# Silu from tanh, with sum and product on VectorE, in a fused attention, Mamba and feed-forward kernel

**Profile.** How to read it: one execution, slowest core, us unless ns; L and a number is a source line. 1 busy time by engine, 2 the same in 40 slices (tenths; PEclk the granted TensorE clock), 3 DMA queues, 4 the chain that set the end, 5 groups by cost and what they waited for, 6 DMA issues and landing times.

```text
span 1376.6 us, 23668 instructions
## 1 busy us (share of the span) xinstructions
PE 1161.3 (84%) x8757; PEld 550.2 (40%) x8770; DVE 1040.0 (76%) x1886; ACT 946.3 (69%) x1970; POOL 561.0 (41%) x292
## 2 busy tenths in 40 slices
PE   4389999999988999989888999989989999863553
PEld 3234444544534444434434434444433434342121
DVE  5677878777569998786669999686559998824975
ACT  3237777777878888565878888565878886745422
POOL 1431100121218999210319999210309997001630
PEclk9669999999999999898989999898989999986896
DMA  5376555545444656244435555243434654010210
GB/s 182 82 101 96 99 94 100 100 80 120 77 80 101 120 113 120 42 80 99 69 74 102 121 111 119 45 77 93 70 65 95 105 92 61 1 40 20 62 42 8
DMA packets 67283, 115.57 MB, mean 84 GB/s; under 512 B 17952, under 2 KB 44448, under 8 KB 60128
## 3 DMA queue, kind: packets, MB, share of 16 engines
q1 hardware_dynamic: 67168, 114.06, 43.8%
HBM read 59.33 MB, written 1.18 MB: 44 GB/s over the span
## 4 chain that ended last, share of the span: by engine, by line
PE 47%; DVE 19%; POOL 12%; ACT 11%; issue 7%; DMA 2%; SPq 1%; POOLq 0%; DVEq 0%
PE ps_s L621 12%; PE ps_o L633 11%; PE ps_m L609 9%; DVE mx L1071 5%; POOL xc L1034 4%; ACT prob L809 3%; PE misc L653 3%; POOL hs L1027 2%; PE misc L661 2%; DVE hs L1245 2%; DVE wbuf L1245 2%; PE misc L708 2%; POOL wbuf L1027 2%; POOL wbuf L971 1%; POOL xbuf L971 1%
## 5 line engine op out<-in xcount | busy, mean ns | idle before, releaser
L1071 DVE TENSOR_REDUCE mx<-ps_m 128x1 f32<-128x512 f32 x1024 | 663.7, 683 | 217.1 <-PE ps_m L609 213.6
L809 ACT ACTIVATE prob<-ps_s 128x512 f32<-128x512 f32 x1024 | 579.6, 598 | 242.8 <-PE ps_s L621 238.8
L621 PE MATMUL ps_s<-qp,kp 98*128 98x256 bf16 x2048 | 405.4, 280 | 43.7 <-ACT prob L809 41.1
L609 PE MATMUL ps_m<-kp,qp 96*128 96x512 bf16 x1024 | 403.4, 395 | 30.0 <-DMA qp<-qpart 19.1
L633 PE MATMUL ps_o<-prob,v_all 128*17 128x256 f32 x4096 | 328.1, 393 | 0.1
L621 PEld LDWEIGHTS ps_s<-qp,kp 98*128 98x128 bf16 x2048 | 155.0, 99 | 361.8 <-ACT prob L809 248.1
L997 POOL TENSOR_TENSOR kpart<-krest,kpart 128x512 bf16<-128x512 f32 x59 | 69.6, 1180 | 241.1 <-ACT kpart L841 207.9
L990 POOL TENSOR_TENSOR krest<-krest,kpart 128x512 f32<-128x512 f32 x28 | 32.4, 1157 | 302.3 <-ACT kpart L832 302.3
L633 PEld LDWEIGHTS ps_o<-prob,v_all 128*17 128x17 f32 x4096 | 68.2, 96 | 164.0 <-issue 141.9
L971 POOL TENSOR_TENSOR xbuf<-u_s,bc 128x1024 f32<-128x1024 f32 x32 | 78.8, 2464 | 128.9 <-DVE u_s L1219 107.0
L609 PEld LDWEIGHTS ps_m<-kp,qp 96*128 96x128 bf16 x1024 | 101.2, 99 | 75.1 <-DVE mx L1071 36.5
(11 more groups left out here) (171 smaller groups left out, 1146.2 us busy)
## 6 DMA issues: line engine op xcount, KB each, us to landing
kp<-kpart SPq DMA_DIRECT2D x384, 128.0 KB, 3.3
ctx_c<-in_ctxT SPq DMA_DIRECT2D x120, 256.0 KB, 3.2
bc<-bc_scratch SPq DMA_DIRECT2D x128, 128.0 KB, 3.5
qp<-qpart SPq DMA_DIRECT2D x384, 8.0 KB, 3.2
wbuf<-in_winT SPq DMA_DIRECT2D x4, 1024.0 KB, 7.9
x_next<-in_x SPq DMA_DIRECT2D x8, 256.0 KB, 3.6
kp<-in_wgT SPq DMA_DIRECT2D x1, 1024.0 KB, 7.6
kp<-in_wuT SPq DMA_DIRECT2D x1, 1024.0 KB, 9.6
```

Source lines behind the costliest of these rows:

```text
L609: mm(ps_m[:, U % 3, :], qp[0:SROWS, slot, t * P:(t + 1) * P], kp[0:SROWS, slot, c * 512:(c + 1) * 512], start=True, stop=True).then_inc(s_ ...
L621: last = mm(ps_s[:, i % 2, j * NQ:(j + 1) * NQ], kp[0:MROWS, slot, k * P:(k + 1) * P], qp[0:MROWS, slot, :], start=True, stop=True)
L809: f(prob[:, T % 2, half * 512:(half + 1) * 512], ps_s[:, i % 2, :], ACT.Exp).then_inc(s_exp, 1)
L1071: v.tensor_reduce(mx[:, head % 2, u // NC, u % NC:u % NC + 1], ps_m[:, U % 3, :], AX_X, ALU.max).then_inc(s_red, 1)
```

**Timings so far.**

- median of 3 runs: 1373.68 us (1373.29 to 1375.56)
- profiled execution, its own time: 1378.38 us
- its span: 1376.6 us
- TensorE matmul busy: 1161.3 us (84%)
- VectorE busy: 1040.0 us (76%)
- ScalarE busy: 946.3 us (69%)
- GpSimd busy: 561.0 us (41%)
- mean granted TensorE clock: 0.926

**Task.**

```python
x = x + xattn(layernorm(x), ctx)        # 16 heads of 16, 4096 keys, softmax
# Mamba block on layernorm(x), d_inner 512, 16 states:
xp, z = split(x @ in_proj_w.T)
xc = causal_conv4(xp) + conv_b
xa = silu(xc)
dl, Bm, Cm = split(xa @ x_proj_w.T)
delta = softplus(dl @ dt_proj_w.T + dt_proj_b)
h = exp(delta * A) * h + (delta * xa) * Bm      # a scan over the positions
y = (sum over states of h * Cm + D * xa) * silu(z)
x = x + y @ out_proj_w.T
x = x + ffn(layernorm(x))               # activations of 8 bits, ternary weights
```

**Change tried.** In the passes (b other than AFTER) Silu(x) is made as x * (0.5 * tanh(x / 2) + 0.5). Tanh is on ScalarE, in a table set that has the exponential too; the scaled sum and the product are on VectorE. The tanh of xc goes to `delta`, that of zs to `dBu`, both unused at that time. The set is loaded at step (2, 4), the tanhs are at (2, 5) and (2, 6), the set with the logarithm is loaded again at (3, 0). xproj stays at (2, 7). The last batch's blocks keep Silu.

```diff
-        job(2, 5, "silu")
+        job(2, 4, "silu_set")
+        job(2, 5, "silu", 0)
+        job(2, 6, "silu_mul", 0)
+        job(2, 6, "silu", 1)
+        job(2, 7, "silu_mul", 1)
+        job(3, 0, "silu_back")
...
+        silu_of = ((xc, delta), (zs, dBu))
...
 # ScalarE
-                if kind == "silu":
+                if kind == "silu_set" and b != AFTER:
+                    nc.scalar.preload_act_table_set("exp_and_others")
+                if kind == "silu_back" and b != AFTER:
+                    nc.scalar.preload_act_table_set("natural_log_exp_and_others")
+                if kind == "silu" and b != AFTER:
+                    src, tmp = silu_of[what[1]]
+                    act.wait_ge(s_conv, nth_mix(b, 3, 3))
+                    if what[1]:
+                        free_wait(act, b, ("in", 3))
+                    f(tmp[:, :, :], src[:, :, :], ACT.Tanh, scale=0.5).then_inc(s_tanh[what[1]], 1)
+                if kind == "silu" and b == AFTER and what[1] == 0:
                     act.wait_ge(s_conv, nth_mix(b, 3, 3))
                     f(xc[:, :, :], xc[:, :, :], ACT.Silu).then_inc(s_silu, 1)
                     free_wait(act, b, ("in", 3))
                     f(zs[:, :, :], zs[:, :, :], ACT.Silu).then_inc(s_silu, 1)
                     nc.scalar.preload_act_table_set("natural_log_exp_and_others")
...
 # GpSimd
                 if kind == "start_y":
                     pool.wait_ge(s_du, nth_mix(b, 2, 2))
+                    pool.wait_ge(s_silu, nth_mix(b, 2, 2))
...
 # VectorE
+                if kind == "silu_mul" and b != AFTER:
+                    src, tmp = silu_of[what[1]]
+                    dve.wait_ge(s_tanh[what[1]], nth_mix(b, 1, 1))
+                    link(v.tensor_scalar(tmp[:, :, :], tmp[:, :, :], 0.5, 0.5, ALU.mult, ALU.add))
+                    v.tensor_tensor(src[:, :, :], src[:, :, :], tmp[:, :, :], ALU.mult).then_inc(s_silu, 1)
```

More of the change, by code:

```diff
@@ L413, in build @@
         s_silu = sem("silu_ready")
+        s_tanh = [sem("tanh_of_half_x_ready"), sem("tanh_of_half_z_ready")]
         s_nabs = sem("minus_abs_ready")
```

**Outcome.** Faster: a run takes 0.81% less time than it did.

| | before | after |
|---|---|---|
| median, us | 1373.79 (10 runs) | 1361.51 (10 runs) |
| ratio after / before | | 0.9919, 95% interval 0.989 to 0.9948 |
| profiled execution's span, us | 1376.6 | 1356.8 |
| its granted clock, mean | 0.926 | 0.939 |

By the ratio the kernel is faster by 0.81%, 11.1 us of 1373.7 (7.1 to 15.1 by the interval). The ratio and its interval are taken from the runs and are not the quotient of the two medians, which lie 12.3 us apart. The two profiled executions stand 19.8 us apart, more than the medians, so the spans alone are a poor guide and the stretch of the change has to be measured by itself. In the experiments the kernel before has 26 runs with a median of 1371.38 us.

What follows compares the result with a forecast made beforehand. The prediction took ScalarE alone to limit the passes around the change. A gain of 1.8 us a pass, 2 us with extras, times three passes gave 6 us and a forecast of 1368 us, range 1362 to 1373.5.

Steps and rivals of the forecast that it cites:

- ScalarE's block alone limits the passes there: Around the change in all three passes: ScalarE held 4.6 us in one piece, TensorE stands 3.17 us, granted clock 0.72.
- nothing of ScalarE's work is removed: Two loads of 1.28 us and two activations of about 1.0 us stay, dealt out over four steps, each piece hidden.
- VectorE needs 2.1 us for x on the path: VectorE's two operations for x before xproj, each pass: 427 ns doubled plus 1.23 us, 2.1 us in all.
- VectorE starts on x only 0.9 us behind the tanh: First pass: tanh of x ends near 381.6; VectorE, its maxima first, starts near 382.5 and ends near 384.6.
- xproj at the full clock takes 2.3 us: The eight xproj matmuls, first pass: 3.13 x 0.72, about 2.3 us, ending at 386.9 instead of 388.7.
- The sum, 1.8 us a pass and 2 with its extras: Gain per pass up to xproj's end, 1.8 us; 2 us after tenths for held maxima and exponentials; three passes, 6 us.
- The maxima held up by the z part: VectorE's maxima delayed by its operations for z, each pass: a few tenths of a microsecond less gain.
- The rival: VectorE's 4.2 us a pass stops first-attention-pass scores, clock falls anyway, 1377 us; slower by over 0.2% was given 0.08.

**Why the prediction came out too small, with the right mechanism.**

Main cause of the outcome. Before, a table load, two Silus and a load held ScalarE for 4.6 us in each of three passes, no exponential could run between them, TensorE stood 3.17 us and then ran at the low level of its clock, 1.2 GHz, through most of xproj. Tanh shares a table set with the exponential, so the four pieces can be dealt out. From the last tap's sum to the xproj copy each pass takes 8.74 us instead of 11.88, 3.14 us less, 9.4 us for three. Of the 3.14 us, 1.63 are the clock's: filler matmuls in the idle time, with the block left as it was, took that much off and made the kernel 0.54% faster. The other 1.51 us are put down to TensorE's standing still. The 9.4 us are most of the 11.1 us by which the kernel got faster. The same Tanh kernel with its four pieces in one block ran at 1.0028 times the time of before, so the order of the work is the cause, and not the cheaper function.

The steps of the prediction, one by one:

- That ScalarE's block alone limits the passes there, and that TensorE's clock falls behind it: right. The wait of 3.17 us and the granted clock of 0.72 are gone, and after the change the clock is 1.00 through the stretch. The Trainium skill, page "TensorE: Matmul & The Clock Gate", Part 1, describes the gate as half rate at rest, released by activity; the run with filler matmuls, which changed only TensorE's activity, agrees. A second fall of the clock, told below, doesn't fit that as it stands: it came while TensorE was busy in all of the 6.40 us before it.
- That nothing of ScalarE's work is removed, and that it is hidden when dealt out: right but for one wait. ScalarE is 946.3 us busy before and 945.2 after. The load that came first wasn't hidden in full: TensorE stood 0.74 us for the scores behind it. A load costs 1.28 us here; it starts 0.02 us behind the exponentials ahead of it (374.36 + 1.09, then 375.47), and the next activation starts 0.02 us behind it (375.47 + 1.28, then 376.77). The Trainium skill, page "ScalarE: Activation LUTs", section "What ACT_TABLE_LOAD costs", has the same 1283 ns for the load and adds 1380 ns of drain; the trace shows no such drain, and the measurement decides.
- That VectorE needs 2.1 us for x on the path: nearly, 1.95 us. The sum with the scalars took 0.69 us where doubling a 512-column row of 0.427 us gave 0.85. By these two some 0.16 us of an operation is fixed and isn't doubled, an estimate. The trace of the kernel before had a row of the very form and length, 691 ns:

```profile
L1206 DVE TENSOR_SCALAR wbuf<-u_s 128x1024 f32<-128x1024 f32 x4 | 2.8, 691 | 1.1 <-ACT u_s L909 1.1
```

- That VectorE starts on x only 0.9 us behind the tanh, held by its maxima, and ends near 384.6: wrong, and the largest miss. The maxima didn't hold it, and it started 0.03 us behind the tanh. Put on the time scale of before (2.75 us later), VectorE ended at 383.5 us and xproj began at 383.6, 1.0 us earlier than forecast. TensorE waited only 0.83 us for it, and leaving all of VectorE's part out shortened the stretch by 0.91 us and no more.
- That xproj at the full clock takes 2.3 us, as 3.13 x 0.72: too long, it takes 1.93. The granted clock of a whole window (0.72) was used for a group that ran slow for most of its length; in pass 2 of the kernel before the same group took 3.51 us, and 1.93 / 3.51 is 0.55:

```profile
691.96 3.51 PE L714 MATMUL misc<-xc,xp_s 128*48 128x256 f32 x8
```

- The sum, 1.8 us a pass and 2 with its extras, was mis-sized by these last two terms, VectorE's end and xproj's time: 1.8 + 1.0 + 0.4 = 3.2 us, against 3.14 measured. The maxima held up by the z part, put at a few tenths, cost about 0.1 us.
- Not foreseen: a second fall of the clock, about 6 us behind the start of the copy of xproj's result, worth 3.1 us a time. It came in 4 of 12 passes with the block in one piece and in none of 12 otherwise; why is open. At that rate it adds about 3 us a launch, and 9.4 + 3 = 12.4 us lies within the measured 7.1 to 15.1 us, as 9.4 us alone does.
- The rival, that VectorE's 4.2 us a pass stop the scores of the first attention pass and the clock falls all the same: refuted. The stretch from the copy of xproj's result to the start of y is 29.1 to 29.3 us with VectorE's part and without it, and with it the clock stays at 1.00 around xproj.

The median, 1361.5 us, lies just below the low end of the range of 1362 to 1373.5 us; by the ratio, 0.9919 of 1373.7, the time is 1362.6 us and just inside it. Of gain 6 us were forecast and 11.1 came, and their interval, 7.1 to 15.1, doesn't reach the forecast.

**What to carry to other kernels.**

A long stall on an engine that feeds TensorE is paid twice, once for the standing and once for the slow clock behind it; here the shares were about 1.5 and 1.6 us of each 3.1. So look for a function in a table set that the neighbouring work needs anyway, and cut the loads and activations into short pieces, at most 1.3 us here; two pieces of 2.3 us already brought nearly all of it (0.9926 against 0.9919), though the clock fell in one pass of three. When a step's end is worked out, take the waits of the helping engine from the moment its input is ready rather than adding all of its queue, and take a slow group's full-clock time from a group at full clock rather than from a window's mean.

**What the runs showed of the hardware.**

- TensorE's clock can fall a second time while it is busy all the time: in pass 3 of a second trace of the kernel before it was granted 1.00 for 6.40 us with TensorE busy throughout, and the window of 10 us from 1003 on, busy 10.00, shows 0.77.
- With the work in two pieces of 2.3 us, the same idle times, 0.80 and 0.89 us, were followed by a slow xproj (2.66 us) in one pass and by a fast one (1.93 us) in the next.
- A kernel can gain from matmuls that compute nothing: 14 a pass, about 3.0 us of TensorE's time each pass, made it 0.54% faster.
